# Scores of two key-tile pairs in a row, then the products of two pairs, in an attention kernel

## The diff under test

The twelve steps s become six blocks k of two pairs. TensorE makes both score pairs of the block, then most units, then the products of the two pairs of the block before, then the units listed in `UNITS_LAST`. The rest of the order is rewritten to suit: ScalarE takes two exponentials per block and sets its copies behind them; GpSimd adds one odd pair per block (in block k the pair 2k + 1, for k over 0, so that the last one of a group comes in its last block); VectorE's order is below. On TensorE the row sums of the group before stand between the scores and the units of block 1, and on VectorE the merge of its and GpSimd's sums comes at block 0, ahead of the block's units, where before it was at step 2. The work itself, tile sizes and operands are the same. Left out here are the orders of ScalarE and GpSimd.

```diff
--- before.py
+++ after.py
@@ -71,28 +71,31 @@
 
 
 
-UNIT_STEP = [0, 1, 1, 3, 3, 4, 5, 6, 6, 8, 8, 9]
+NB = NP // 2
+UNITS_FIRST = [(0, 1), (3, 4), (5, 6), (8, 9), (10, 11), ()]
+UNITS_LAST = [(2,), (), (7,), (), (), ()]
 PT = 4
 
-FILLS = [f for s in range(NP) for f in [("S", s)] + [("M", u) for u in range(NU) if UNIT_STEP[u] == s]]
+FILLS = [f for k in range(NB) for f in [("S", 2 * k), ("S", 2 * k + 1)]
+         + [("M", u) for u in UNITS_FIRST[k] + UNITS_LAST[k]]]
 NSLOT = 3
 assert len(FILLS) % NSLOT == 0 and NU % NSLOT == 0
 
-HALF_STEP, ADD_STEP, MERGE_STEP, SUM_STEP, INV_STEP, DIAG_STEP, BC_STEP, OUT_STEP = 1, 1, 2, 3, 4, 5, 6, 7
-TABLE_STEPS = [3, 4, 5, 6, 7, 8]
+MERGE_STEP, HALF_STEP, ADD_STEP, SUM_STEP, INV_STEP, DIAG_STEP, BC_STEP, OUT_STEP = 0, 1, 1, 1, 1, 2, 2, 3
+TABLE_STEPS = [0, 0, 1, 2, 2, 3]
 
 
 
 BUILDS = {
-    (0, 1): ("E", 2, 0, 0), (0, 6): ("R", 0, 0), (0, 8): ("E", 2, 1, 0),
-    (1, 1): ("E", 2, 2, 0),
-    (2, 1): ("E", 0, 0, 1), (2, 6): ("R", 4, 1), (2, 8): ("E", 0, 1, 1),
-    (3, 1): ("E", 0, 2, 1), (3, 6): ("R", 3, 1), (3, 8): ("E", 1, 0, 1),
-    (4, 1): ("E", 1, 1, 1), (4, 6): ("R", 2, 1),
-    (5, 1): ("E", 1, 2, 1), (5, 6): ("R", 1, 1),
+    (0, 0): ("E", 2, 0, 0), (0, 3): ("R", 0, 0), (0, 4): ("E", 2, 1, 0),
+    (1, 0): ("E", 2, 2, 0),
+    (2, 0): ("E", 0, 0, 1), (2, 3): ("R", 4, 1), (2, 4): ("E", 0, 1, 1),
+    (3, 0): ("E", 0, 2, 1), (3, 3): ("R", 3, 1), (3, 4): ("E", 1, 0, 1),
+    (4, 0): ("E", 1, 1, 1), (4, 3): ("R", 2, 1),
+    (5, 0): ("E", 1, 2, 1), (5, 3): ("R", 1, 1),
 }
 ROW_BUILDS = [(g, what[1], what[2]) for (g, s), what in BUILDS.items() if what[0] == "R"]
-HI_STEP, LO_STEPS = 9, (10, 11)
+HI_STEP, LO_STEPS = 4, (5, 5)
 FIRST_ROWS = (2, 3, 4, 1)
 
 
@@ -622,31 +625,37 @@
             def head(it, first, last):
                 for g in range(NG):
                     has_units = not (last and g == NG - 1)
-                    for s in range(NP):
-                        if s == NP - 1 and has_units:
+                    for k in range(NB):
+                        for s in (2 * k, 2 * k + 1):
+                            drained(it, g, ("S", s), has_units)
+                            score_pair(it, g, s, FILLS.index(("S", s)) % NSLOT)
+                        if k == SUM_STEP and not (first and g == 0):
+                            row_sums(*before(it, g))
+                        if k == NB - 1 and has_units:
                             if not (first and g == 0):
                                 pe.wait_ge(o_scaled, it * NG + g)
                             else:
                                 pe.wait_ge(max_row_set, 1)
                             max_rows(*after(it, g))
-                        for kind, n in FILLS:
-                            if kind == "S" and n == s:
-                                drained(it, g, (kind, n), has_units)
-                                score_pair(it, g, n, FILLS.index((kind, n)) % NSLOT)
-                            elif kind == "M" and UNIT_STEP[n] == s and has_units:
-                                drained(it, g, (kind, n), has_units)
-                                max_unit(*after(it, g), n, FILLS.index((kind, n)) % NSLOT)
-                        if s > 0:
-                            products(it, g, s - 1)
+                        if has_units:
+                            for u in UNITS_FIRST[k]:
+                                drained(it, g, ("M", u), has_units)
+                                max_unit(*after(it, g), u, FILLS.index(("M", u)) % NSLOT)
+                        if k > 0:
+                            products(it, g, 2 * k - 2)
+                            products(it, g, 2 * k - 1)
                         elif not (first and g == 0):
+                            products(*before(it, g), NP - 2)
                             products(*before(it, g), NP - 1)
-                        if not (first and g == 0):
-                            if s == SUM_STEP:
-                                row_sums(*before(it, g))
-                            if s == BC_STEP:
-                                broadcast(*before(it, g))
+                        if k == BC_STEP and not (first and g == 0):
+                            broadcast(*before(it, g))
+                        if has_units:
+                            for u in UNITS_LAST[k]:
+                                drained(it, g, ("M", u), has_units)
+                                max_unit(*after(it, g), u, FILLS.index(("M", u)) % NSLOT)
 
             over_heads(pe, head)
+            products(NIT - 1, NG - 1, NP - 2)
             products(NIT - 1, NG - 1, NP - 1)
             row_sums(NIT - 1, NG - 1)
             broadcast(NIT - 1, NG - 1)
...
@@ -1064,29 +1071,33 @@
 
             def head(it, first, last):
                 for g in range(NG):
-                    for s in range(NP):
+                    more = not (last and g == NG - 1)
+                    for k in range(NB):
+                        if k > 0 and more:
+                            for u in UNITS_LAST[k - 1]:
+                                max_unit(*after(it, g), u)
                         if not (first and g == 0):
-                            if s == ADD_STEP:
+                            if k == MERGE_STEP:
+                                merge(*before(it, g))
+                            if k == OUT_STEP:
+                                output(*before(it, g))
+                            if k == ADD_STEP:
                                 add_half(*before(it, g))
-                            if s == MERGE_STEP:
-                                merge(*before(it, g))
-                            if s == INV_STEP:
-                                inverse(*before(it, g))
-                            if s == OUT_STEP:
-                                output(*before(it, g))
-                        if s >= 3 and s % 2 == 1:
-                            add_pair(it, g, s - 1)
-                        if not (last and g == NG - 1):
-                            for u in range(NU):
-                                if UNIT_STEP[u] == s:
-                                    max_unit(*after(it, g), u)
-                        for k, (bg, d, nxt) in enumerate(ROW_BUILDS):
-                            if bg == g and s in LO_STEPS and not (nxt and last):
-                                low_rows(len(FIRST_ROWS) + ND * it + k, d, LO_STEPS.index(s))
+                        if k > 0:
+                            add_pair(it, g, 2 * k)
+                        if k == INV_STEP and not (first and g == 0):
+                            inverse(*before(it, g))
+                        if more:
+                            for u in UNITS_FIRST[k]:
+                                max_unit(*after(it, g), u)
+                        for n, (bg, d, nxt) in enumerate(ROW_BUILDS):
+                            for part, lo_step in enumerate(LO_STEPS):
+                                if (bg, lo_step) == (g, k) and not (nxt and last):
+                                    low_rows(len(FIRST_ROWS) + ND * it + n, d, part)
 
             over_heads(dve, head)
+            merge(NIT - 1, NG - 1)
             add_half(NIT - 1, NG - 1)
-            merge(NIT - 1, NG - 1)
             inverse(NIT - 1, NG - 1)
             output(NIT - 1, NG - 1)
```

More of the change, by code:

```diff
@@ L757, in head @@
                 for g in range(NG):
-                    for s in range(NP):
-                        if s == HALF_STEP and not (first and g == 0):
+                    for k in range(NB):
+                        if k == HALF_STEP and not (first and g == 0):
                             half(*before(it, g))
-                        if s == NP - 1 and not (last and g == NG - 1):
+                        exp(it, g, 2 * k)
+                        exp(it, g, 2 * k + 1)
+                        if k == NB - 1 and not (last and g == NG - 1):
                             set_max_row(*after(it, g))
[L763 to L770, removed]
-                        for k, (bg, d, nxt) in enumerate(ROW_BUILDS):
-                            if (bg, HI_STEP) == (g, s) and not (nxt and last):
+                        for c, table_step in enumerate(TABLE_STEPS):
+                            if table_step == k and not (last and g == NG - 1):
+                                nit, ng = after(it, g)
+                                if c == 0 and ng % 2 == 0:
+                                    built = len(FIRST_ROWS) + ND * it + {0: 4, 2: 0, 4: 1}[ng]
+                                    act.wait_ge(rows_ready, 2 * built)
+                                copy_rows(nit, ng, c)
+                        for n, (bg, d, nxt) in enumerate(ROW_BUILDS):
+                            if (bg, HI_STEP) == (g, k) and not (nxt and last):
                                 act.wait_ge(k_rows_set, NQB * NCB * (it * NG + g + 2))
-                                round_rows(len(FIRST_ROWS) + ND * it + k, d)
+                                round_rows(len(FIRST_ROWS) + ND * it + n, d)
```

(54 more changed lines are left out.)

## The program it belongs to

```python
qkv = group_norm(x) @ w_qkv                       # 2 x 3072 tokens, 512 -> 3 x 8 heads x 64
attn = einsum('bhqd,bhkd->bhqk', q, k) * 64**-0.5
attn = softmax(attn + (rel_row_tab[rel_row] + rel_col_tab[rel_col]), axis=-1)
out = einsum('bhqk,bhkd->bhqd', attn, v)
y = x + out.reshape(2, 64, 48, 512) @ w_out
```

## The kernel as it stood

| quantity | us |
|---|---|
| median of 3 executions (range) | 3996.51 (3994.94 to 3996.82) |
| span of the profiled execution | 3992.8 |
| TensorE matmuls busy in the span | 3779.2 (95%) |
| VectorE busy | 2984.6 (75%) |
| GpSimd busy | 2234.8 (56%) |
| ScalarE busy | 2183.2 (55%) |
| TensorE matmuls busy from 600 to 3600 us | 2906.4 of 3000.0 |

### Profiler output for the unedited kernel

The page is one execution under the profiler, slowest core; times in us unless marked ns, Lnnn a source line. Parts: engine busy times, 40 slices in busy tenths (PEclk is TensorE's granted clock), DMA queues, the critical chain, the costliest instruction groups (busy, mean ns, idle before and its releaser), DMA issues.

```text
span 3992.8 us, 55345 instructions
## 1 busy us (share of the span) xinstructions
PE 3779.2 (95%) x17480; PEld 2177.4 (55%) x17480; DVE 2984.6 (75%) x4107; ACT 2183.2 (55%) x2180; POOL 2234.8 (56%) x1109
## 2 busy tenths in 40 slices
PE   5999699999999999999999999999999999999979
PEld 4888455555555555555555555555555555555557
DVE  6222478887878788888788888888787878788734
ACT  2222266665666556566666566666566666666521
POOL 0000356676766676667666666666666767676420
PEclk9999799999999999999999999999999999999989
DMA  6656623333332324242334243333333332333246
GB/s 224 166 161 163 165 46 83 86 80 91 77 85 69 90 63 107 64 105 58 91 67 104 65 104 66 89 68 89 74 78 91 80 90 68 84 74 93 61 143 248
DMA packets 221552, 390.12 MB, mean 98 GB/s; under 512 B 124640, under 2 KB 126944, under 8 KB 207968
## 3 DMA queue, kind: packets, MB, share of 16 engines
q1 hardware_dynamic: 221280, 386.54, 38.6%
HBM read 147.39 MB, written 88.08 MB: 59 GB/s over the span
## 4 chain that ended last, share of the span: by engine, by line
PE 80%; issue 9%; DVE 9%; DMA 1%; POOL 0%; ACT 0%; DVEq 0%; SPq 0%; POOLq 0%; ACTq 0%
PE ps L596 23%; PE ps L579 15%; PE ps L549 12%; PE ps L583 11%; PE ps L523 10%; DVE junk L1008 4%; PE ps L665 3%; PE ps L604 2%; DVE acc_d L1028 2%; PE ps L611 2%; DVE rows L987 2%; PE ps L558 1%; DMA v_stage<-in_w_qkv 1%; POOL bias L803 0%; DVE maxes L1008 0%
## 5 line engine op out<-in xcount | busy, mean ns | idle before, releaser
L733 ACT ACTIVATE pT<-ps 128x1024 f32<-128x1024 f32 x1152 | 1181.9, 1026 | 1154.8 <-PE ps L583 1149.4
L1008 DVE CUSTOM_DVE_ANT_0 junk<-ps,bias 128x1024 bf16<-128x1024 f32 x1152 | 1377.6, 1221 | 505.5 <-PE ps L549 500.8
L840 POOL TENSOR_TENSOR acc_p<-acc_p,pT 128x1024 f32<-128x1024 f32 x384 | 985.8, 2567 | 672.8 <-ACT pT L733 672.8
L579 PEld LDWEIGHTS ps<-q_rows,k_rows 127*128 127x128 f32 x4608 | 785.0, 190 | 867.9 <-issue 622.1
L596 PE MATMUL ps<-pT,v_sb 128*64 128x512 f32 x4608 | 1245.5, 619 | 0.6 <-DVE o_sum L1046 0.4
L579 PE MATMUL ps<-q_rows,k_rows 127*128 127x256 f32 x4608 | 1036.1, 306 | 34.6 <-issue 34.4
L583 PE MATMUL ps<-q_hi,k_st 128*128 128x512 f32 x2304 | 911.6, 396 | 0.0
L549 PE MATMUL ps<-k_mov,q_hi 128*128 128x512 f32 x2304 | 677.3, 399 | 52.0 <-DVE maxes L1008 39.8
L719 ACT ACTIVATE k_rows<-rows 64x1024 fp32r<-64x1024 f32 x576 | 608.1, 1056 | 30.5 <-DVE rows L987 16.4
L1028 DVE TENSOR_TENSOR acc_d<-acc_d,pT 128x1024 f32<-128x1024 f32 x384 | 589.5, 1535 | 39.4 <-ACT pT L733 34.3
L803 POOL TENSOR_TENSOR bias<-row_t,col_t 128x1920 bf16<-128x1920 f32 x144 | 539.4, 3747 | 4.7 <-DMA col_t<-in_col_win 4.3
(11 more groups left out here) (74 smaller groups left out, 2751.1 us busy)
## 6 DMA issues: line engine op xcount, KB each, us to landing
k_rows<-k_mov SPq DMA_DIRECT2D x192, 768.0 KB, 9.2
q_scratch<-qk_stage SPq DMA_DIRECT2D x96, 256.0 KB, 3.8
k_scratch<-qk_stage SPq DMA_DIRECT2D x96, 256.0 KB, 3.2
q_hi<-q_scratch SPq DMA_DIRECT2D x192, 128.0 KB, 8.3
k_mov<-k_scratch SPq DMA_DIRECT2D x48, 512.0 KB, 3.9
k_st<-k_scratch SPq DMA_DIRECT2D x48, 512.0 KB, 4.2
x_sb<-in_xT SPq DMA_DIRECT2D x8, 1536.0 KB, 11.3
v_scratch<-v_stage SPq DMA_DIRECT2D x48, 256.0 KB, 2.6
```

The costliest lines, as they stand in the source:

```text
L579: nc.tensor.matmul(bank[:, qb * n:(qb + 1) * n], k_rows[0:KB, g % 2, qb, j * 128:(j + 1) * 128], q_rows[0:KB, g % 2, qb * n:(qb + 1) * n], ...
L733: nc.scalar.activation(pT[:, s % PT], ps_slot[slot], ACT.Exp).then_inc(exp_done, 1)
L840: nc.gpsimd.tensor_tensor(acc_p[:], src, pT[:, s % PT], ALU.add).then_inc(pool_added, 1)
L1008: nc.vector.tensor_tensor_reduce(out=junk[:, c, :], in0=ps_slot[slot].rearrange("p a n -> p (a n)"), in1=bias[:, cb, c, row:row + KU], sca ...
```

## On the chip

Change in run time: +11.0%.

The changed kernel takes 4435.69 us, median of 4 executions (4428.75 to 4442.97), against 3996.11 us for the kernel before: a ratio of 1.110, 95% interval 1.1084 to 1.1116. It is 440 us slower, over 96 groups of queries some 4.6 us for each.

The account below looks back on a forecast made before the run. The prediction took TensorE to bound the attention stage, its matmuls busy 2906.4 us of 3000. From 3996.5 us it took 86 for fewer trips and 10 for idle time at group ends: about 3900 us, range 3840 to 3960.

Parts of the forecast that it names:

- fewer trips between scores and products: On TensorE, going from scores to products and back costs 0.18 us; five trips fewer a group, over 96 groups: 86 us.
- the old wait for the maxima at a group's end: TensorE's idle time at a group's end, 1.22 us in the row shown, should go since units end in block 4.
- a wait of about the same length there: net perhaps 10 us gained: VectorE's last rows and merge precede the next group's units 0 and 1; the new wait about equals the old 1.22 us.
- strongest way to the other side: VectorE's piece holds block 1's scores 2 us more in some 80 groups: 160 us lost, about 4070 us; slower: 0.11.

## Looking back

### Why the prediction was wrong

The prediction forecast 3900 us, in a range of 3840 to 3960. The measured time is 4435.69 us, 440 us above the kernel before.

The main cause of the loss is VectorE's new order at a group's end, in which two row corrections and the merge of the sums stand ahead of the maxima of units 0 and 1, and are held there by GpSimd: TensorE's scores wait 366 us for those maxima, and after such waits TensorE runs at its lower clock. With that order alone put into the kernel before, TensorE still alternating, the time was 4639.32 us; there it was the merge that was held, 4.25 us on average. With the merge put behind those units and the rows cut to 64 columns, the changed kernel was back at 3988.85 us, ratio to the kernel before 0.9991 (0.9980 to 1.0002). With all order as changed and only GpSimd's sums and table builds cut to a few columns, it took 3699.30 us.

- That fewer trips between scores and products would gain time was right, but the term was too small. The prediction put a trip at 0.18 us, read from the scores alone, and five trips in each of 96 groups at 86 us. A block of two pairs and two units takes 4.87 us against 5.22 us for two steps before. Of these 0.35 us scores and units give 0.20, as forecast, and the products 0.15, which the prediction had not seen: in a row they take 1.87 us for two pairs, against 2.02. At 0.35 us a trip the term is 168 us. That the gain is real shows in the run with short GpSimd instructions, 297 us under the kernel before. Not all of that is trips: 76 us of it is idle time of TensorE (214 us before, 137 there), and the kernel before was not run with short GpSimd instructions.
- That the old wait for the maxima at a group's end would go was right: the matmuls that transpose them wait 11.9 us in the whole of the changed kernel, where they waited 51.7 us in the kernel before, and the units' wait falls from 39.8 to 9.2 us.
- The step that failed is "a wait of about the same length there: net perhaps 10 us gained", for VectorE's piece ahead of units 0 and 1. The prediction took the length of that piece from VectorE's own instructions, and saw one row of 3.16 us without asking why it was not 1.15. It is GpSimd that sets the length. In one group of the changed kernel the piece lasts 9.35 us (2038.43 to 2047.78): its pair of rows lasts 7.45 us and ends 0.95 us after a bias build of GpSimd; rows cut to a fourteenth of their columns still take a median 2.42 us where 0.28 is possible; with short GpSimd instructions whole rows take 1.23 us. The Trainium skill, SBUF — State Buffer, Who interferes with whom, says that a VectorE instruction with two inputs in SBUF contends with a GpSimd instruction that reads SBUF, and that the one which comes second waits until the first has ended. The traces agree: the rows, sums and merge have both inputs in SBUF and are held, and the maxima, which take one input from PSUM, keep a mean of 1.22 us in both kernels; of the 848 that ran beside a GpSimd instruction in the changed kernel none took over 1.23 us.
- The merge had a second way to be late: it needs GpSimd's last sum of the group. In the kernel before it stood behind the maxima of the first units, and the row sums that need it waited 3.3 us in the whole run. With the merge alone moved behind them again, the changed kernel took 4154.98 us, 281 us less.
- The prediction named the loss as its strongest way to the other side, at about 4070 us, and gave it the wrong size twice. The wait became 366 us over 96 groups, 3.8 us each, where it had put 2 us more in 80. And it left out the clock. Behind a wait of 3.80 us the trace has TensorE busy through 8.94 us at a granted clock of 0.53; over the run, 846 us at the lower level where the kernel before had 98. Of those 846 us TensorE was busy in 704, against 38 before; at half speed that is an estimated 333 us of the loss. With the waits filled by matmuls that nobody needs, 12 in each group, the mean clock rose from 0.905 to 0.986, the same work kept TensorE busy 303 us less, and the time fell by 243 us, to 4193.08. The Trainium skill, TensorE: Matmul & The Clock Gate, Terms, reckons the penalty as the time at the lower level times the share of pulses held back; by that the 748 us more at that level would cost an estimated 374 us. The trace gives less, since part of the time at the lower level is TensorE's own waiting.

The two traces split the 440 us roughly, as an estimate: 293 us more idle time of TensorE (506 us, from 214), 333 us for the lower clock, and some 185 us less for shorter work, which is near the 168 us of the trips. The split is not exact, since waits, clock and shorter trips act on each other and the ends of matmuls are modelled.

### What to carry to other kernels

When instructions are reordered on one engine, look at what each of the other engines runs in that moment: an elementwise instruction of VectorE with both inputs in SBUF can last until the GpSimd instruction beside it has ended (here 4.47 us for a merge of 1.23), so keep such work, and whatever waits for GpSimd, behind the work that frees the matmul engine's buffers. A row of the profile whose longest instruction is three times its shortest at one shape, as here 1.15 and 4.36 us, can be a wait in disguise; find what ends just before it ends. And price a wait of TensorE with the slow stretch behind it: here waits of 366 us brought a lower clock that cost an estimated 333 us more.

### What the runs showed of the hardware

- A VectorE instruction held by GpSimd counts as busy for the whole time. The merge lasts 1.23 us undisturbed and 4.47 us beside a bias build of 3.46 us; two rows of 64 columns lasted 5.73 us, where the shortest single one took 0.28 us.
- Going from the scores (rounded float32 type, 128 weight columns) to the products (plain float32, 64 weight columns) and back cost TensorE 0.35 us a trip, a part of it inside the products. Which of the two, type or columns, makes the cost was not tried.
- A wait of 1.22 us of TensorE left the granted clock at 1.00, and one of 3.80 us was followed by 8.94 us at a mean of 0.53. Twelve extra matmuls in each group kept the clock up and made the kernel 243 us faster.
